# The gate moved into the last norm, a ring of eight fetched rows, and a final sum split between two engines

## The edit

The last norm becomes a block of its own kind that also loads the routing tables, clears the fetch ring, stores `xn` in four chunks, starts the loads of the kept expert weights, and computes gates and top two for each chunk. The routed block starts from the choices. In it `hit` is laid out by expert, `members` is written contiguously, `passed` and `owner` are computed behind the last row hits, the row hits come in four parts in place of two, and ScalarE runs one Gelu on a small tile right after its Exp. The ring of fetched rows has eight places in place of six. At the end ScalarE scales the second result of each row and VectorE adds four tiles of it in one instruction. The core of the diff:

```diff
-W_RING, X_RING, Y_RING = 4, 6, 4
+W_RING, X_RING, Y_RING = 4, 8, 4
...
+def gated_norm_phase(nc, k):
+    with ExitStack() as ctx:
+        sem = lambda n: ctx.enter_context(nc.semaphore(f"norm3_{n}"))
+        var_ready, std_ready, rstd_ready, xn_ready = sem("var_ready"), sem("std_ready"), sem("rstd_ready"), sem("xn_ready")
+        turned, xnT_ready, gates, step = sem("turned"), sem("xnT_ready"), sem("gates"), sem("step")
+        block = ctx.enter_context(nc.Block())
+        gb = k.bank[4:8]
+        @block.sync
+        def _(sp):
+            sp.dma_start(k.route[:, :], k.in_route[:, :]).then_inc(k.route_loaded, 16)
+            for c in range(C):
+                sp.wait_ge(xn_ready, TC * (c + 1))
+                sp.dma_start(k.xn_rows[TC * P * c:TC * P * (c + 1), :].rearrange("(t p) d -> p t d", p=P),
+                             k.xn[:, TC * c:TC * (c + 1), :]).then_inc(k.xn_stored, 16)
+            sp.dma_start(k.up_all[:, :, :], k.in_up.rearrange("e p f -> p e f")).then_inc(k.kept_loaded, 16)
+            sp.dma_start(k.b2_all[:, :], k.in_b2.rearrange("e d -> (e d)").partition_broadcast(P)).then_inc(k.kept_loaded, 16)
+        @block.gpsimd
+        def _(pool):
+            pool.memset(k.xg[:, :, :], 0.0)
+            pool.wait_ge(k.route_loaded, 16)
+            pool.tensor_copy(k.count_w[:, :], k.route[:, R_COUNT:R_RESET])
+            pool.tensor_copy(k.iotas[:, :], k.route[:, R_TILES:R_VAL])
+            pool.tensor_copy(k.vals[:, :], k.route[:, R_VAL:R_EXPERT])
+        @block.vector
+        def _(dve):
+            dve.tensor_scalar(k.ve[:, :], k.mv[:, :, 1], EPS, None, ALU.add).then_inc(var_ready, 1)
+            dve.wait_ge(std_ready, 1)
+            dve.reciprocal(k.rstd[:, :], k.std[:, :]).then_inc(rstd_ready, 1)
+            dve.wait_ge(rstd_ready, 1)
+            for t in range(T):
+                dve.tensor_scalar(k.xn[:, t, :], k.x[:, t, :], k.mv[:, t, 0:1], k.rstd[:, t:t + 1],
+                                  ALU.subtract, ALU.mult).then_inc(xn_ready, 1)
+            dve.wait_ge(k.next_loaded[1], 16 * len(k.attention_loads[1]))
+            for c in range(C):
+                tiles = slice(TC * c, TC * (c + 1))
+                dve.wait_ge(gates, c + 1)
+                dve.tensor_tensor(k.g[:, tiles, :], gb[c][:, 0:TC * E].rearrange("p (t e) -> p t e", e=E),
+                                  k.gate_b_rows[:, :].unsqueeze(1).to_broadcast([P, TC, E]), ALU.add).then_inc(step, 1)
+                dve.wait_ge(step, 2 * c + 1)
+                for t in range(TC * c, TC * (c + 1)):
+                    last = dve.max(k.top[:, t, :], k.g[:, t, :])
+                last.then_inc(step, 1)
+                dve.wait_ge(step, 2 * c + 2)
+                for t in range(TC * c, TC * (c + 1)):
+                    dve.max_index(k.top_i[:, t, :], k.top[:, t, :], k.g[:, t, :])
+        @block.scalar
+        def _(act):
+            act.wait_ge(var_ready, 1)
+            act.activation(k.std[:, :], k.ve[:, :], ACT.Sqrt).then_inc(std_ready, 1)
+            for c in range(C):
+                act.wait_ge(turned, c + 1)
+                act.activation(k.xnT[:, c * CW:(c + 1) * CW], k.bank[c][:, :], ACT.Copy
+                               ).then_inc(xnT_ready, 1)
+        @block.tensor
+        def _(pe):
+            def gate(c):
+                pe.wait_ge(xnT_ready, c + 1)
+                for t in range(TC):
+                    mm = pe.matmul(gb[c][:, t * E:(t + 1) * E], k.xnT[:, (TC * c + t) * P:(TC * c + t + 1) * P], k.gate_w[:, :],
+                                   start=True, stop=True)
+                mm.then_inc(gates, 1)
+            pe.wait_ge(k.next_loaded[1], 16 * len(k.attention_loads[1]))
+            for c in range(C):
+                for t in range(TC):
+                    pe.wait_ge(xn_ready, TC * c + t + 1)
+                    mm = pe.transpose(k.bank[c][:, t * P:(t + 1) * P], k.xn[:, TC * c + t, :], k.ident[:, :])
+                mm.then_inc(turned, 1)
+                if c:
+                    gate(c - 1)
+            gate(C - 1)
...
-            sp.dma_start(k.route[:, :], k.in_route[:, :]).then_inc(route_loaded, 16)
-            sp.dma_start(k.xn_rows.rearrange("(t p) d -> p t d", p=P), k.xn[:, :, :]).then_inc(xn_stored, 16)
-            sp.dma_start(k.up_all[:, :, :], k.in_up.rearrange("e p f -> p e f")).then_inc(kept_loaded, 16)
-            sp.dma_start(k.b2_all[:, :], k.in_b2.rearrange("e d -> (e d)").partition_broadcast(P)).then_inc(kept_loaded, 16)
...
-                sp.wait_ge(y_added, 2 * TC * (c + 1))
+                sp.wait_ge(y_added, 5 * (c + 1))
...
-            pool.memset(k.xg[:, :, :], 0.0).then_inc(pool_ready, 1)
-            pool.wait_ge(route_loaded, 16)
-            pool.tensor_copy(k.count_w[:, :], k.route[:, R_COUNT:R_RESET]).then_inc(pool_ready, 1)
-            pool.tensor_copy(k.iotas[:, :], k.route[:, R_TILES:R_VAL]).then_inc(pool_ready, 1)
-            pool.tensor_copy(k.vals[:, :], k.route[:, R_VAL:R_EXPERT]).then_inc(pool_ready, 1)
...
-            pool.wait_ge(pool_ready, 1)
-            pool.wait_ge(xn_stored, 16)
+            pool.wait_ge(k.xn_stored, 16 * C)
...
-            pe.wait_ge(k.next_loaded[1], 16 * len(k.attention_loads[1]))
-            for t in range(T):
-                mm = pe.matmul(k.bank[0][:, t * E:(t + 1) * E], k.xnT[:, t * P:(t + 1) * P], k.gate_w[:, :],
-                               start=True, stop=True)
-            mm.then_inc(gates, 1)
-            pe.wait_ge(pool_ready, 2)
...
-                if n % T == 0:
-                    pe.wait_ge(row_hits, n // T + 1)
+                if n % 8 == 0:
+                    pe.wait_ge(row_hits, n // 8 + 1)
...
+            act.activation(k.warm[:, :], k.g_diff[:, :], ACT.Gelu)
...
+            for c in range(C):
+                act.wait_ge(y_back[c], 32)
+                for t in range(TC * c, TC * (c + 1)):
+                    act.activation(k.y_back[:, 1, t, :], k.y_back[:, 1, t, :], ACT.Copy, scale=k.p[:, 1, t:t + 1]).then_inc(y_scaled, 1)
...
-            dve.wait_ge(k.next_loaded[1], 16 * len(k.attention_loads[1]))
-            dve.wait_ge(gates, 1)
-            g_psum = k.bank[0][:, 0:T * E].rearrange("p (t e) -> p t e", e=E)
-            done(dve.tensor_tensor(k.g[:, :, :], g_psum, k.gate_b_rows[:, :].unsqueeze(1).to_broadcast([P, T, E]), ALU.add))
-            for t in range(T):
-                last = dve.max(k.top[:, t, :], k.g[:, t, :])
-            done(last)
-            for t in range(T):
-                last = dve.max_index(k.top_i[:, t, :], k.top[:, t, :], k.g[:, t, :])
-            done(last)
             dve.tensor_tensor(k.g_diff[:, :], k.top[:, :, 1], k.top[:, :, 0], ALU.subtract).then_inc(expd, 1)
             done(dve.tensor_copy(k.top_f[:, :, :].rearrange("p r t -> p t r"), k.top_i[:, :, 0:2]))
-            dve.wait_ge(route_loaded, 16)
-            choices = lambda ap: ap.rearrange("p r t e -> p (r t) e")
-            done(dve.tensor_tensor(choices(k.hit), r_[:, R_EXPERT:R_END].unsqueeze(1).to_broadcast([P, 2 * T, E]),
-                                   k.top_f[:, :, :].rearrange("p r t -> p (r t)").unsqueeze(2).to_broadcast([P, 2 * T, E]), ALU.is_equal))
-            dve.tensor_tensor(k.members[:, :, :].rearrange("p e t -> p t e"), k.hit[:, 0, :, :], k.hit[:, 1, :, :], ALU.add
+            for r in (0, 1):
+                last = dve.tensor_tensor(k.hit[:, r, :, :], r_[:, R_EXPERT:R_END].unsqueeze(2).to_broadcast([P, E, T]),
+                                         k.top_f[:, r, :].unsqueeze(1).to_broadcast([P, E, T]), ALU.is_equal)
+            done(last)
+            by_expert = lambda ap: ap.rearrange("p e t -> p (e t)")
+            dve.tensor_tensor(k.members[:, :], by_expert(k.hit[:, 0, :, :]), by_expert(k.hit[:, 1, :, :]), ALU.add
                               ).then_inc(members_ready, 1)
...
-            dve.tensor_tensor(k.passed[0:1, :, :], k.tiles_to[0:1, :].unsqueeze(1).to_broadcast([1, NT, E]),
-                              r_[0:1, R_TILES:R_TILES + NT].unsqueeze(2).to_broadcast([1, NT, E]), ALU.is_le)
-            dve.tensor_reduce(k.owner_f[0:1, :], k.passed[0:1, :, :], AX.X, ALU.add)
-            dve.tensor_scalar(k.owner[0:1, :], k.owner_f[0:1, :], float(E - 1), None, ALU.min).then_inc(owners_ready, 1)
             for r in (0, 1):
-                last = dve.tensor_tensor(k.hit[:, r, :, :], k.hit[:, r, :, :], k.rank[:, :, :].rearrange("p e t -> p t e"), ALU.mult)
+                last = dve.tensor_tensor(k.hit[:, r, :, :], k.hit[:, r, :, :], k.rank[:, :, :], ALU.mult)
...
-            done(dve.tensor_reduce(k.slot[:, :], choices(k.hit), AX.X, ALU.add))
+            done(dve.tensor_reduce(k.slot[:, :].rearrange("p (r t) -> p r t", r=2), k.hit[:, :, :, :].rearrange("p r e t -> p r t e"), AX.X, ALU.add))
...
-            for r in (0, 1):
-                half = slice(T * r, T * (r + 1))
-                dve.tensor_tensor(k.row_hit[:, half, :], k.iotas[:, NT:NT + P].unsqueeze(1).to_broadcast([P, T, P]),
```

(94 more changed lines are left out.)

## The computation

```python
gates = xf @ gate_w.T + gate_b                 # xf: layernorm of x, (2048, 128)
weights, indices = jax.lax.top_k(gates, 2)
weights = jax.nn.softmax(weights, axis=-1)
for e in range(8):
    w_e = jnp.sum(weights * (indices == e), axis=-1, keepdims=True)
    h = jax.nn.gelu(xf @ w1[e] + b1[e], approximate=False)     # (2048, 512)
    out = out + w_e * (h @ w2[e] + b2[e])
x = x + out
```

## Baseline

| | us |
|---|---|
| median of 3 runs (1667.9 to 1669.16) | 1668.86 |
| the profiled execution, its own time | 1669.09 |
| its span in the profile | 1667.4 |
| normalised rows `xn` on VectorE (L125) | 1509.44 to 1513.63 |
| routed block's first matmul | 1515.10 |
| first gate addition on VectorE (L1029) | 1522.18 |
| first row fetch on GpSimd (L909) | 1542.73 |
| end of the last send (L915) | 1650.87 |
| read-back issued | 1652.16 |
| final additions on VectorE (L1117) | 1656.16 to 1664.66 |
| end of the span | 1667.4 |

### Its profile

The page is one execution under the profiler, slowest core; times in us unless marked ns, Lnnn a source line. Parts: engine busy times, 40 slices in busy tenths (PEclk is TensorE's granted clock), DMA queues, the critical chain, the costliest instruction groups (busy, mean ns, idle before and its releaser), DMA issues. The chain is left out here.

```text
span 1667.4 us, 30716 instructions
## 1 busy us (share of the span) xinstructions
PE 1471.0 (88%) x11729; PEld 657.5 (39%) x11729; DVE 1165.0 (70%) x1556; ACT 1045.8 (63%) x1992; POOL 226.3 (14%) x314
## 2 busy tenths in 40 slices
PE   6768889999998999786799999999999999984774
PEld 3433343343334444332233333333333333343774
DVE  6756799999714011247999999999999998336223
ACT  2434568768885322223188888888888888861552
POOL 4122121211110000021000000000000000000674
PEclk9567899999999999965599999999999999995898
DMA  4200000000000000020000000000000000003455
GB/s 167 79 13 14 14 14 8 8 13 8 2 1 1 1 0 0 9 95 26 0 4 10 9 8 8 8 8 8 8 8 8 8 8 1 1 2 124 114 142 144
DMA packets 34286, 45.91 MB, mean 28 GB/s; under 512 B 6001, under 2 KB 18750, under 8 KB 33632
## 3 DMA queue, kind: packets, MB, share of 16 engines
q1 hardware_dynamic: 29535, 38.76, 7.7%
q0 software_dynamic: 2496, 4.21, 0.8%
q10 hardware_dynamic: 2112, 1.05, 0.2%
HBM read 36.06 MB, written 8.85 MB: 27 GB/s over the span
## 5 line engine op out<-in xcount | busy, mean ns | idle before, releaser
L628 DVE TENSOR_REDUCE maxp<-banks 128x2 f32<-128x1024 f32 (+3 forms) x800 | 941.7, 1199 | 121.1 <-PE banks L475 61.8
L611 ACT ACTIVATE probs<-banks 128x512 f32<-128x512 f32 x1568 | 842.3, 596 | 219.9 <-PE banks L501 172.8
L520 PE MATMUL banks<-probs,V 128*9 128x256 f32 (+3 forms) x6016 | 488.0, 399 | 3.7 <-POOL probs L575 3.0
L501 PE MATMUL banks<-Q,K 64*128 64x512 f32 (+3 forms) x1664 | 436.5, 485 | 8.1 <-ACT probs L611 4.7
L475 PE MATMUL banks<-K,Q 64*128 64x512 f32 (+3 forms) x1664 | 379.7, 437 | 61.1 <-DVE maxp L628 35.2
L501 PEld LDWEIGHTS banks<-Q,K 64*128 64x128 f32 x1664 | 181.0, 188 | 364.9 <-ACT probs L611 299.0
L475 PEld LDWEIGHTS banks<-K,Q 64*128 64x128 f32 x1664 | 181.3, 200 | 107.5 <-DVE maxp L628 73.6
L520 PEld LDWEIGHTS banks<-probs,V 128*9 128x9 f32 x6016 | 91.2, 88 | 252.7 <-ACT probs L611 194.8
L561 POOL CAST Q<-Q 32x512 fp32r<-32x512 f32 x64 | 38.8, 607 | 671.1 <-ACT Q L599 669.1
L808 PE MATMUL banks<-work,flex 128*128 128x512 f32 x256 | 110.5, 592 | 0.0
L575 POOL TENSOR_SCALAR_AFFINE_SELECT probs<-probs 128x256 f32<-128x256 f32 (+1 forms) x112 | 47.6, 439 | 363.7 <-ACT probs L611 363.0
(11 more groups left out here) (157 smaller groups left out, 918.8 us busy)
## 6 DMA issues: line engine op xcount, KB each, us to landing
ew<-in_down SPq DMA_DIRECT2D x39, 256.0 KB, 2.8
Q<-q_rows SPq DMA_DIRECT2D x256, 32.0 KB
tables<-in_tables SPq DMA_DIRECT2D x2, 2048.0 KB, 8.9
q_rows<-qb SPq DMA_DIRECT2D x8, 512.0 KB, 2.8
up_all<-in_up SPq DMA_DIRECT2D x1, 2064.0 KB, 12.3
flex<-in_h SPq DMA_DIRECT2D x2, 1024.0 KB, 7.9
x<-in_x SPq DMA_DIRECT2D x4, 256.0 KB, 3.9
xn_rows<-xn SPq DMA_DIRECT2D x1, 1024.0 KB, 6.8
```

The costliest lines, as they stand in the source:

```text
L501: mm = pe.matmul(ebank(e)[:, at:at + CW - low], k.K[rows, 2 * g + block, kt * P:(kt + 1) * P], k.Q[rows, n % 3, block, low:CW], start=True ...
L520: mm = pe.matmul(acc[32 * j:32 * j + HD + 1, low + a:low + z], k.V9[:, kt, g * HG + j, :], k.probs[:, tile, at + a:at + z], start=(s == 0) ...
L611: act.activation(k.probs[:, number % 8, :], ebank(e), ACT.Exp, scale=scale).then_inc(e_done, 1)
L628: dve.tensor_reduce(dst, src, AX.X, ALU.max).then_inc(m_done, 1)
```

## Forecast, written ahead of the run

Bounds: ahead of the expert loop, each step waiting for the one before; inside, GpSimd's fetches and sends, 103.2 us. Savings of 5.35, 4.5 and 1.5 us, together 11.35 us: 1668.86 - 11.35 = 1657.5 us, range 1654.5 to 1662.

## Measured

Change in run time: -0.53%.

The changed kernel takes 1660.1 us (median of six runs, 1657.43 to 1661.56) against 1669.01 us (six runs, 1665.76 to 1670.15): a ratio of 0.9947, 95% interval 0.9934 to 0.9960, so 8.9 us less, between 6.7 and 11.0 us.

What follows compares the result with a forecast made beforehand.

Steps and rivals of the forecast that it cites:

- All three terms of the sum: Savings forecast ahead of the expert loop (5.35 us), in the loop (4.5 us) and in the tail (1.5 us).
- Choices earlier by 3.8 us: Ahead of the loop: last gate some 1.4 us earlier, top two behind it 2.4 us more, by working chunk by chunk.
- The rival that the norm's block would end only behind the loads of the kept weights: End of the norm's block: SyncE first puts 2 MB of kept weights behind the stores, 4 us lost; slower in all: 0.02.
- Lists shorter by 1.55 us: Choices to first fetch: contiguous members save about 0.45 us, products with rank 0.2 us, moved passed and owner 0.9 us.
- the moved owners: Lists ahead of the loop: passed and owner move under the list matmuls, cost perhaps 0.2 us net, save 0.9 us.
- GpSimd without a break, 4.5 us saved: Expert loop: GpSimd works without a break, 103.2 us plus 0.4 us of stray gaps, for 108.14 us before.
- the Gelu table, loaded earlier, takes off 1.28 us: Loop start: loading the Gelu table earlier shortens GpSimd's 4.08 us wait for the first result by 1.28 us.
- The rival of the prediction, weights that crowd the row fetches: Loop start: weights asked for with the list crowd row fetches, 4.2 us, and the 4.08 us wait stays; slower: 0.02.
- Final sum, 1.5 us saved: Tail: VectorE's 8.5 us of adds become sixteen of 0.27 us and four wide of about 0.6 us, some 7 us.

## Afterwards

### Why the prediction was right, and where its terms were off

The prediction was 1657.5 us (1654.5 to 1662), 11.35 us saved; 8.9 us were, and the 11.35 us lie just outside the measured 6.7 to 11.0 us. Where the time would come from was right: mostly the stretch ahead of the expert loop and GpSimd's wait before its first send. All three terms of the sum were too large (4.6 us measured for 5.35, about 3.0 for 4.5, 0.7 for 1.5), and one rival was real in small.

**The main cause.** Two things make the kernel faster, in about this order. The first row fetch comes 4.6 us earlier after the last norm's start (30.53 for 35.12 us), and 3.2 to 3.4 us of it is gate and top two taken inside the norm: with these alone put back behind the norm, the fetch came at 33.71 us. And GpSimd, which the loop is bound by, waits less. From the first fetch to the end of the last send took 108.14 us before and 103.88, 105.51 and 106.11 us in three profiles with the changed loop, 3.0 us less in the mean. That is the ring of eight: the last of the first fetches ends 10.34 us after the first one starts, in place of 7.72 us, so 2.6 us of the wait for the first result are filled with work, and that wait is 0.66, 1.73 and 1.82 us where it was 4.08 us. With six places, all else as changed, it was 4.70 us again and the stretch took 110.46 us. The split final sum adds 0.7 us. Together 4.6 + 3.0 + 0.7 = 8.3 us, inside the measured 6.7 to 11.0 us. The stages of the kernel before were seen in one profile only.

**Choices earlier by 3.8 us: right.** Expected were 1.4 us at the last gate and 2.4 us at top two behind it. Measured: the last chunk's gate addition starts 12.98 us after the norm's start, where the one addition before started at 14.57 us, 1.6 us earlier; the choices came 3.6 us earlier (14.85 for 18.45 us), so 2.0 us come from behind the gate. The prediction's own figures there (3.9 us, a quarter stays, 0.3 us for the change of block) make 2.6 us, not the 2.4 us it wrote; measured, VectorE stands idle for 0.59 us between the last index search and the choices. The rival that the norm's block would end only behind the loads of the kept weights, priced at 4 us, did not show: there is no more than these 0.59 us. TensorE pays for the gates as forecast: transposes and gates fill it from 1507.76 to 1518.37 us.

**Lists shorter by 1.55 us: mis-sized, 0.99 us (16.67 to 15.68 us).** The term at fault is the moved owners, 0.9 us expected. With them put back alone the lists took only 0.45 us more. In their old place they add 0.82 us, not their 1.11 us of work (choices to the end of the row hits 13.75 us against 12.93 us). And in the new place 0.37 us are paid again (end of the row hits to the reading of the lists 0.91 us against 0.54 us), because `owner_f` ends at 1534.09 us, after the last list matmuls (1533.72 us). The sum of the slots, which now reads `hit` in its new layout, also takes 0.58 us for 0.42 us.

**GpSimd without a break, 4.5 us saved: near in one profile (4.26 us), too much as a rule.** The step that failed is "the Gelu table, loaded earlier, takes off 1.28 us". The first result came 9.83, 10.88 and 10.99 us after the first fetch, where it came 10.63 us after it before: in the mean no earlier (0.06 us). Two things stand against the 1.28 us, beside a clock that rose at different times. The smaller one is the table's own price. Without the early load, it runs under the first tile's up matmuls, 1.91 us at the low clock, and the second tile's matmuls start only 0.43 us later. The trace before showed this already: the load (1547.65 to 1548.93) ended before the up matmuls of that tile did (1549.03). A row that stands on the chain of waits is not a price when another engine is busy for as long beside it.

**The rival of the prediction, weights that crowd the row fetches: real, at a fifth of its price.** This is the larger of the two. With the owners late, the first four expert weights are asked for together with the first rows. Traffic from the first fetch to the second turned tile went from 32 GB/s to 171 GB/s, and the second tile was turned 5.0 to 5.3 us after the first fetch instead of 4.12 us. Holding three of the four loads until two tiles were turned brought that to 4.10 us at 98 GB/s, the first result 0.84 us forward at the same granted clock, and took GpSimd's wait away (0.30 us between instructions). The prediction had priced it at 4.2 us. The 0.84 us are twice the 0.43 us that the early table gave; in the length of the loop, 103.66 us for 103.88 us, they show as 0.22 us only, as GpSimd had little wait left there (0.66 us for 0.30 us).

The Trainium skill, "DMA: Bandwidth & Descriptors", section "SWDGE vs HWDGE vs iDMA", says that DMAs issued from GpSimd and those issued from SyncE and ScalarE use the same 16 DMA engines, and that each of these takes turns between its queues. The trace agrees: rows fetched by GpSimd land later when SyncE's loads are in flight (second tile turned at 5.00 us), and as before when three of four are held (4.10 us).

**Final sum, 1.5 us saved: mis-sized, 0.7 us.** The form was right (with the old sum put back alone, the stretch from the read-back's issue to the end took 15.26 us, against 15.24 before and 14.55 in the changed kernel). The wide add takes 0.69, not 0.6 us; four multiply-adds take 1.14, not 1.08 us; ScalarE needs 1.28 us for its four, so VectorE waits 0.24 us for it in two of the four chunks; and the third chunk's sum starts at 1649.13 us, about 0.17 us late, as its rows had not landed (0.77 us after the wide add before it, 0.60 us in the second and fourth chunk).

### What to carry to other kernels

When one engine issues all transfers of a loop, add up its own work first: here 78 issues with their gaps are about 103.2 us (80.05 us of work and 77 gaps of 0.30 us), the shortest loop seen, without any wait, took 103.66 us, and a change of the loop that leaves these issues as they are can only win back the waits above that. Deepen the ring until the first result is there before the engine has run out of fetches, and keep bulk loads out of the few microseconds in which the first small fetches decide when that is. Price a table load or a moved step by when its consumer starts, not by its own length.

### What the runs showed that was not expected

The first result, and with it the first send, is set partly by when TensorE's clock rises. TensorE stands idle for 4.7 to 5.8 us before the first turn, and the granted clock is 0.50 from the first fetch to the second turn in every kernel of this study; the first tile's eight up matmuls then take 1.9 us in all of them. In the changed kernel's profile the second tile's took 1.61 us and the first tile's down matmuls 1.06 us; with six places in the ring, 1.91 and 1.92 us. The rise from 1.2 to 2.4 GHz came that much later, and the granted clock from the first fetch to the first result was 0.58 there and 0.51 here. One unchanged loop took 103.88 to 106.11 us, a spread as large as most single parts of this change, and the clock explains part of it only. Of these 2.23 us, 1.17 us stand before the first send: 0.30 us come from the later second turn, the rest goes with the later rise. Another 0.9 us are the wait of 1.19 us near the loop's end (0.30 us between instructions else), at a granted clock of 1.00; no run tested its cause. A part worth 0.4 us shows in the starts inside the first tile, not in the length of the loop or in the kernel's time.

With six places in the ring, the loop of the one profile lost more than the wait before the first send. That wait is 4.70 - 0.66 = 4.0 us longer than in the changed kernel's profile (2.6 us for the two fetches, 1.4 us for the later first result). Of the other 2.5 us of 110.46 - 103.88 = 6.6 us, about 2.1 us are four later waits of GpSimd for results, up to 0.94 us each, and 0.5 us are longer issues (80.54 for 80.05 us of work). That the later waits are the ring's is not shown: single waits of 1.19 and 1.01 us near the loop's end stand in two profiles with eight places too, and the one inside the loop comes after TensorE had been idle for 2.39 us for fetched rows and the granted clock was 0.63 (1563 to 1567 us).
